# Four graph layers on one core: node stages by groups of seven blocks, block-diagonal weights, and four scatter tables in place of sixteen

## The chip, the cores and the metric

The kernel runs on one NeuronCore of a Trainium2 chip. The number that counts is device time in microseconds (us) of one execution; three executions were timed, and one more was recorded by the profiler. Engines are named as in the profile: PE (TensorE, matrix products and transposes; PEld its weight loads), DVE (VectorE), ACT (ScalarE), POOL (GpSimd, which here issues every indirect DMA), SP (SyncE, which issues the plain DMAs).

## What is computed

Four message-passing layers over 6250 nodes of 64 features and 200000 edges, each followed by a residual and a layer norm. Cut to what matters:

```python
x = layernorm(x + L0(x, edge_attr_64))        # one-head attention with edge features
x = layernorm(x + L1(x))                      # two dot-product attention layers, 4 heads, ELU between
x = layernorm(x + L2(x, edge_weight1))        # two spline convolutions, K = 2
x = layernorm(x + L3(x, node_vec))            # weighted gather and scatter, and the node's own row
# L0: alpha = edge softmax over dst; z = segment_sum(alpha * ([x[src], e] @ W_ne), dst)
#     out = relu([x, z] @ W_out)
# L2: msg = (1 - u) * (x @ W[0])[src] + u * (x @ W[1])[src]
#     out = segment_sum(msg, dst) / max(count, 1) + x @ lw + b, then relu
# L3: h = x @ W.T; out = segment_sum over edge_index[0] = src of (h * node_vec)[dst], plus its own row
```

The edges are sorted by `dst`. In the first three layers the sum runs over `dst`, so messages of neighbouring edges meet in neighbouring nodes. In the last layer it runs over `src`, in no order: it is a true scatter.

## The kernel before

**Tiling.** Nodes are 49 blocks of 128 (`BLOCKS`), and a group is `GB` = 7 blocks, so there are `GROUPS` = 7. A node array such as `xN`, `hN` or `linN` is 128 partitions x 49 x 64. Edges are tiles of 128, 8 tiles to a chunk (`CH`), 202 chunks in all (`CHUNKS`), so a pass takes 202 x 8 = 1616 tiles.

**A layer's stages.** First a node stage: `project` multiplies the node features by the layer's weights, and SP writes the result to a table in DRAM. Then the gather pass: for each chunk SP loads a block of indices (`load_idx`), POOL issues eight indirect DMAs (L532) that fetch 128 table rows each into a slot, and PE, DVE and ACT turn the rows into sums over `dst` by one-hot products that gather in the PSUM tile `acc`. There are five such passes (`PASSES`): one "ef", two "dot", two "spline". The attention passes use 16 slots, the spline ones 4. The last layer has a scatter stage in place of a gather pass: per chunk POOL issues eight indirect DMAs that add rows to tables in DRAM (L550). DRAM holds 16 such tables (`TABLES`, `sums_d`), one for each scatter of two chunks, and they are added up at the end. They are cleared by 32 DMAs that SP issues when the preparation is done (L389, L390).

**How `project` works.** It is spread over three engines, with a loop over the seven groups in each. ACT copies the group's rows to `tmpP` (L585). PE transposes the 7 blocks one by one (L714, 64 features to 64 partitions), ACT copies the result to `xT` (L588, L589), PE multiplies block by block with contraction over 64 partitions (L721, two instructions each in the profile, as these are fp32), and DVE copies the product out of PSUM (`evac_ef`, `evac_dot`, `evac_spline`, `evac_out`, `evac_sum`). There is one PSUM region for the transposes and one for the products. SP's loop issues the table write of a group when its copy is done (L404, semaphore `p_ev`), and waits for all seven writes to land (`n_tab`) before it loads the first indices for POOL.

**Around it.** `divide` and `layer_norm` are single DVE instructions over all 49 blocks (3136 columns), one after the other. `link` makes each wait for the one before. The root of the variance is ACT's (L597). In the first layer's output stage a product with 128 features (`rhsO`, node and aggregate side by side) follows. In the spline layers the product has 192 columns a block: two for the table and `x @ lw`, which DVE puts in `linN`. After a spline pass DVE first copies the sums from PSUM to `accS` (L1308). In the scatter stage PE forms the rows of a chunk (L885, L896), ACT copies them (L661, L670), and DVE works out the keys (L1375 to L1391), which wait for the scatters of the chunk two before, since `idxb` and `sums_out` have two buffers.

**What sets the order.** Nothing is scheduled automatically: every engine has its own program, in the order of the code, and semaphores join them. `Tally` counts what a semaphore must have reached, `hold` is an empty instruction behind a wait.

## Time and profile before

| | |
|---|---|
| device time, median of 3 | 14133.25 us (14127.66 to 14133.47) |
| the profiled execution | 14128.73 us, its span 14126.9 us |
| PE, PEld busy | 8859.6 us (63%), 8399.4 us (59%) |
| DVE, ACT busy | 6155.5 us (44%), 1097.9 us (8%) |
| POOL busy | 10172.8 us (72%) |
| granted TensorE clock, mean | 0.522 |
| chain that ended last: POOL, "issue" | 63%, 22% |
| DMA moved | 876.77 MB, 62 GB/s on average |

The span is the time from the first to the last recorded instruction. Busy time is what the engine's instructions lasted. On POOL a part of the time between two indirect DMAs is not counted as busy; it appears as idle time with the releaser "issue", which means that the engine waited for nothing that the profile shows. The chain that ended last is followed back from the end, and is POOL for the greater part.

### The profile page before, as it was taken

The page shows a single profiled execution, that of the slowest core. Times are in us where ns is not written, and L with a number is a line of the kernel's source. Part 1 is how long each engine was busy: PE and PEld are TensorE (multiplying, and loading weights), DVE is VectorE, ACT ScalarE, POOL GpSimd, SP SyncE. Part 2 cuts the span into 40 slices and gives each one's busy share as a digit, 9 for nine tenths or more (in the row PEclk, how much of TensorE's full clock was granted, in tenths as well). Part 3 has the DMA queues.
Part 4 walks back from the last instruction along what each step waited for, and adds up shares of the span by engine and source line. Part 5 has one row for each costly group of instructions (what it writes and reads, how often), then busy time and mean ns, then how long its engine had stood idle before and what let it go on. Part 6 is the DMA issues. An engine that isn't in the chain of part 4 may idle for free.

```text
span 14126.9 us, 168527 instructions
## 1 busy us (share of the span) xinstructions
PE 8859.6 (63%) x41027; PEld 8399.4 (59%) x41028; DVE 6155.5 (44%) x11244; ACT 1097.9 (8%) x2759; POOL 10172.8 (72%) x9743
## 2 busy tenths in 40 slices
PE   2666656677776577767677776677776544444442
PEld 2565555576676576766666666666666444444442
DVE  2444444455555455555333333333334333333334
ACT  1222221000000000000000000000000000000000
POOL 4777773777774777775677776677776688888885
PEclk9555555555555555555555555555555555555555
DMA  5333431222222222221222222222222444454455
GB/s 141 76 75 77 90 82 34 47 57 55 51 50 41 50 50 55 56 52 36 53 53 53 53 53 48 55 53 53 53 53 46 70 70 70 71 71 71 71 71 113
DMA packets 950725, 876.77 MB, mean 62 GB/s; under 512 B 566035, under 2 KB 686945, under 8 KB 946523
## 3 DMA queue, kind: packets, MB, share of 16 engines
q0 software_dynamic: 492512, 429.29, 21.2%
q1 hardware_dynamic: 458107, 446.49, 11.1%
q14 instruction: 91, 0.75, 0.0%
q8 instruction: 15, 0.25, 0.0%
HBM read 779.90 MB, written 95.10 MB: 62 GB/s over the span
## 4 chain that ended last, share of the span: by engine, by line
POOL 63%; issue 22%; PE 6%; DMA 5%; DVE 3%; SPq 0%; ACT 0%; POOLq 0%; DVEq 0%; ACTq 0%
POOL ring L532 36%; POOL linN L532 12%; POOL sums L550 11%; DMA sums<-ring,idxb 4%; POOL hN L532 4%; PE acc L746 2%; PE acc L721 1%; PE acc L885 1%; PE acc L896 1%; PE acc L817 0%; PE acc L714 0%; DMA big<-sums 0%; DVE hot L1137 0%; DVE idxb L1391 0%; POOL big L519 0%
## 5 line engine op out<-in xcount | busy, mean ns | idle before, releaser
L532 POOL DMA_INDIRECT ring<-tabS,idxb x3232 | 3049.1, 943 | 1248.7 <-issue 984.2
L532 POOL DMA_INDIRECT ring<-tab,idxb x2496 | 2366.9, 948 | 1224.5 <-issue 759.8
L550 POOL DMA_INDIRECT sums<-ring,idxb x1616 | 2492.8, 1543 | 606.4 <-issue 425.3
L1143 DVE TENSOR_TENSOR hot<-sm,relC 128x1024 f32<-128x1024 f32 x1010 | 1236.4, 1224 | 3411.8 <-PE acc L761 2501.9
L757 PE MATMUL acc<-ring,hot 128*128 128x65 f32 x6464 | 1483.3, 421 | 1202.8 <-DMA ring<-tabS,idxb 1202.8
L757 PEld LDWEIGHTS acc<-ring,hot 128*128 128x128 f32 x6464 | 1409.2, 330 | 1278.0 <-issue 1278.0
L746 PEld LDWEIGHTS acc<-msg,hot 128*128 128x128 f32 x9696 | 1967.9, 317 | 177.2 <-issue 176.6
L746 PE MATMUL acc<-msg,hot 128*128 128x68 f32 (+1 forms) x9696 | 1990.5, 404 | 130.0 <-DVE msg L1273 119.5
L532 POOL DMA_INDIRECT linN<-tab,idxb x1776 | 1675.7, 944 | 541.3 <-issue 541.3
L885 PE MATMUL acc<-dstN,hot 128*128 x3232 | 741.4, 424 | 1545.9 <-DVE hot L1137 1545.9
L817 PE MATMUL acc<-dstN,hot 128*128 x6464 | 1439.6, 423 | 430.8 <-DVE hot L1137 426.3
L817 PEld LDWEIGHTS acc<-dstN,hot 128*128 128x128 f32 x6464 | 1398.9, 331 | 484.6 <-issue 481.2
L885 PEld LDWEIGHTS acc<-dstN,hot 128*128 128x128 f32 x3232 | 704.5, 330 | 1582.7 <-issue 1582.7
L761 PE MATMUL acc<-ring,quads 128*128 128x64 f32 x6464 | 1461.2, 421 | 0.0
L761 PEld LDWEIGHTS acc<-ring,quads 128*128 128x128 f32 x6464 | 1427.3, 333 | 0.0
L1137 DVE TENSOR_TENSOR hot<-relrow,sm 128x1024 f32<-128x1024 bf16 (+1 forms) x808 | 982.5, 1220 | 542.5 <-DMA relrow<-rel_d 471.6
L1300 DVE TENSOR_SCALAR quads<-sm,relC,uC 128x128 f32<-128x128 f32 x3232 | 1063.0, 402 | 0.0
L804 PE MATMUL acc<-rhsE,hot 128*128 128x130 f32 x1616 | 483.3, 461 | 613.5 <-DVE quads L1157 439.3
L1391 DVE CAST idxb<-quads 128x8 int32<-128x8 f32 x202 | 36.9, 183 | 1682.8 <-DMA sums<-ring,idxb 1682.7
L804 PEld LDWEIGHTS acc<-rhsE,hot 128*128 128x128 f32 x1616 | 377.9, 324 | 638.9 <-DVE quads L1157 467.3
L896 PE MATMUL acc<-ring,big 128*128 128x64 f32 x3232 | 731.2, 421 | 0.0
L896 PEld LDWEIGHTS acc<-ring,big 128*128 128x128 f32 x3232 | 713.5, 333 | 0.0
(241 smaller groups left out, 6137.1 us busy)
## 6 DMA issues: line engine op xcount, KB each, us to landing
relrow<-rel_d SPq DMA_DIRECT2D x808, 256.0 KB
ring<-keyR_d SPq DMA_DIRECT2D x202, 512.0 KB, 4.9
efs<-eft_dram SPq DMA_DIRECT2D x202, 256.0 KB
ring<-tabS,idxb POOLq DMA_INDIRECT x3232
ring<-tab,idxb POOLq DMA_INDIRECT x2496, 2.4
linN<-tab,idxb POOLq DMA_INDIRECT x1776
sums<-ring,idxb POOLq DMA_INDIRECT x1616, 3.2
sums<-linN SPq DMA_DIRECT2D x16, 1568.0 KB, 17.5
```

Of the source, the lines that this page charges most:

```text
L532: pool.indirect_dma_start(slot(kind, j)[:, r, :], None, table, bass.IndirectOffsetOnAxis(ap=idxb[:, j, r:r + 1], axis=0)).then_inc(g_row[j ...
L550: pool.indirect_dma_start(sums_d[j * CH + r], bass.IndirectOffsetOnAxis(ap=idxb[:, j, r:r + 1], axis=0), sums_out[:, j, r * D:(r + 1) * D] ...
L746: ins = T.matmul(accF[:, ds(at[r], cols)], hot[:, j % 2, r * P:(r + 1) * P], rhs(r), start=False, stop=False)
L757: T.matmul(accF[:, ds(at[r], D + 1)], hot[:, j % 2, r * P:(r + 1) * P], z[:, r, 0:D + 1], start=False, stop=False)
L761: ins = T.matmul(accF[:, ds(at[r], D)], uhot[:, j % 2, r * P:(r + 1) * P], z[:, r, D + 1:ZW], start=False, stop=False)
L804: T.matmul(acc[:, g, q * 2 * ROWS:(q + 1) * 2 * ROWS], efP[:, j, g * (grp // 2) + q, :], rhsE[:, :, :].rearrange("p a w -> p (a w)"), star ...
L817: ins = T.matmul(d, hot[:, j % 2, st * P:(st + 1) * P], dstN[:, ds(o, D)], start=True, stop=True)
L885: ins = T.matmul(acc[:, j, r * D:(r + 1) * D], hot[:, j, r * P:(r + 1) * P], dstN[:, ds(o, D)], start=True, stop=True)
L896: ins = T.matmul(acc[:, 2 + j, r * D:(r + 1) * D], same[:, j, r * P:(r + 1) * P], h_edge[:, j, r * D:(r + 1) * D], start=True, stop=True)
L1137: V.tensor_tensor(to[:, j % 2, :], relrow[:, j % 2, :], rowS.to_broadcast([P, CH * P]), ALU.is_equal).then_inc(hot_rdy, 1)
L1143: V.tensor_tensor(hot[:, j % 2, :].rearrange("p (s n) -> p s n", n=P), iotaS.unsqueeze(1).to_broadcast([P, CH, P]), relC[:, ds(k0, CH)].un ...
L1300: ins = V.tensor_scalar(uhot[:, j, r * P:(r + 1) * P], iotaS, relC[:, ds(k + r, 1)], uC[:, ds(k + r, 1)], ALU.is_equal, ALU.mult)
```

## The change

- **Groups in the code of every engine.** The loops of `project` are unrolled and joined with the stage ahead of them. PE transposes two blocks at once (128 columns to 128 partitions) straight from `xN` or `hN`: four transposes a group, three pairs and one single. The transposes of group g + 1 stand ahead of the products of group g. `xT`, the PSUM bank of the transposes and that of the products have two buffers each.
- **Block-diagonal weights.** `w0`, `wX`, `wZ`, `wD`, `wT`, `wL` hold the weights twice, once for each half of the partitions with zeros beside them, so one product serves a pair of blocks. That takes 35 small loads in place of 24 at the start.
- **Evacuation.** ACT takes the products of the tables out of PSUM. DVE is left with the norm, the divisions and the sums, all by groups of 7 blocks (448 columns), as `norm_a` and `norm_b` around ACT's root.
- **Own rows.** `x @ W_out[0:64]` is done with the first table and added later from `dstN`. `x @ lw` of the spline layers is a second product behind the table's, followed by `own_rows` on DVE, both ahead of the pass's first sums. `means` reads PSUM directly.
- **Table writes.** SP loads the first indices ahead of the seven table writes, and POOL itself waits for the writes to land (`n_tab`).
- **Scatter tables.** Four in place of sixteen. A scatter of tile r goes to table r mod 4 and waits until the scatter before it on that table has landed. The final sum reads the four tables in pieces, a group at a time, and the norm and the output follow by groups.

The core of the diff:

```diff
-TABLES = 2 * CH
-ZW = 2 * D + 1
+TABLES = 4
+ZW = 2 * (D + 1)
...
-                tv = table.rearrange("(b p) w -> p b w", p=P)
-                with loop(sp, GROUPS, [(n_ev, 1), (tab, 16)]) as g:
-                    sp.wait_ge(p_ev, n_ev.next())
...
-                sp.wait_ge(n_tab, tab.v)
+                def write_table():
+                    tv = table.rearrange("(b p) w -> p b w", p=P)
+                    for g in range(GROUPS):
+                        sp.wait_ge(p_ev, n_ev.next())
+                        sp.dma_start(tv[:, g * GB:(g + 1) * GB, :], ...
...
+                pool.wait_ge(n_tab, n_rows.next(16 * GROUPS))
                 with loop(pool, CHUNKS // use, [(got[j], 16) for j in range(use)]):
...
-                        pool.indirect_dma_start(sums_d[j * CH + r],
+                        t = r % TABLES
+                        if not (first and j == 0 and r < TABLES):
+                            pool.wait_ge(w_tab[t], added[t].v)
+                            hold(pool)
+                        added[t].next(16)
+                        pool.indirect_dma_start(sums_d[t],
...
+            def transposes(src, g, fresh=True):
+                q = n_tp.next() - 1
+                if fresh:
+                    pe.wait_ge(p_src, n_src.next())
+                if q > 1:
+                    pe.wait_ge(p_xT, q - 1)
+                hold(pe)
+                for j in range(3):
+                    at = (g * GB + 2 * j) * D
+                    T.transpose(acc[:, q % 2, j * P:(j + 1) * P], src[:, at:at + 2 * D], ident[:, :])
+                at = (g * GB + GB - 1) * D
+                T.transpose(acc[0:D, q % 2, 3 * P:], src[:, at:at + D], ident[:, :]).then_inc(p_tp, 1)
+            def products(g, outs):
+                q = n_o.next() - 1
+                pe.wait_ge(p_xT, q + 1)
+                if q:
+                    pe.wait_ge(p_ev, q - (g > 0))
...
+            def project(src, outs, fresh=True):
+                transposes(src, 0, fresh)
+                for g in range(GROUPS):
+                    if g + 1 < GROUPS:
+                        transposes(src, g + 1, fresh)
+                    products(g, outs)
...
+            def norm_a(g, home):
+                mean, var = nodev[:, 0, blocks(g)], nodev[:, 1, blocks(g)]
+                xg, sq = x3[:, blocks(g), :], node_tmp(home, 1, g)
+                link(V.tensor_reduce(mean, xg, X, ALU.add))
+                link(V.tensor_scalar(mean, mean, 1.0 / D, None, ALU.mult))
+                link(V.tensor_tensor(xg, xg, bc(nodev[:, 0, :], g), ALU.subtract))
+                link(V.tensor_tensor(sq, xN[:, cols(g)], xN[:, cols(g)], ALU.mult))
+                link(V.tensor_reduce(var, sq.rearrange("p (b d) -> p b d", d=D), X, ALU.add))
                 V.tensor_scalar(var, var, 1.0 / D, LN_EPS, ALU.mult, ALU.add).then_inc(n_exp, 1)
+            def norm_b(g, done):
+                mean, sd = nodev[:, 0, blocks(g)], nodev[:, 2, blocks(g)]
                 v.wait_ge(n_expd, n_ex.next())
+                link(V.reciprocal(mean, sd))
+                V.tensor_tensor(x3[:, blocks(g), :], x3[:, blocks(g), :], bc(nodev[:, 0, :], g),
+                                ALU.mult).then_inc(done, 1)
...
+            own_rows(0)
+            linear()
+            spline_layer()
+            own_rows(1)
+            linear()
             v.sem_inc(k_free, 2)
+            last_layer()
...
+            for g in range(GROUPS):
+                v.wait_ge(t_ld[g], 16 * TABLES)
+                for table in sumsT:
+                    link(V.tensor_tensor(xN[:, cols(g)], xN[:, cols(g)], table[:, cols(g)], ALU.add))
+                norm_a(g, accS)
+                if g:
+                    norm_b(g - 1, o_rdy)
```

Three places where the order of an engine's instructions differs. The first is PE in the node stage ahead of the first spline pass, before the change: a loop of seven rounds, in which `ring` holds the copied and the transposed rows and `rhs` the weights.

```order
L714 MATMUL acc<-ident,ring 64x128 [waits p_tmp]
L714 MATMUL acc<-ident,ring 64x128 x6
L721 MATMUL acc<-rhs,ring 128x192 [waits p_ev,p_xT]
L721 MATMUL acc<-rhs,ring 128x192 x6
L67 REGISTER_ALU
L67 COMPARE_AND_BRANCH
```

The same place after: `xN` holds the rows, `msg` the transposed rows, `wT` the table's weights and `wL` those of the own rows.

```order
L833 MATMUL acc<-ident,xN 128x128 [waits p_src,p_xT]
L833 MATMUL acc<-ident,xN 128x128 x2
L835 MATMUL acc<-ident,xN 64x128
L851 MATMUL acc<-wT,msg 128x256 [waits p_xT,p_ev]
L851 MATMUL acc<-wT,msg 128x256 x2
L854 MATMUL acc<-wT,msg 128x128
...
L833 MATMUL acc<-ident,xN 128x128 [waits p_xT]
...
L851 MATMUL acc<-wL,msg 128x128 [waits p_xT,p_ev]
L851 MATMUL acc<-wL,msg 128x128 x2
L854 MATMUL acc<-wL,msg 128x64
```

Seven transposes and seven products of a group became four and four, and the 64 columns of the own rows moved out of the table's product into a second round over all groups.

The second is SP at the start of the first pass, before: the last of 32 zero writes to the scatter tables, then the table writes, then the indices.

```order
L389 DMA sums<-linN 128x3136
L390 DMA sums<-linN 128x64
L67 UNCONDITIONAL_BRANCH
L67 ISA
L404 ISA [waits p_ev]
L404 DMA tab<-big 128x7x65
L67 REGISTER_ALU
L67 COMPARE_AND_BRANCH
L423 DMA idxb<-idx_d 128x8 [waits n_tab,r_dve]
L423 DMA idxb<-idx_d 128x8 [waits r_dve] x7
```

And after, behind the last of 8 zero writes:

```order
L401 DMA sums<-linN 128x3136
L402 DMA sums<-linN 128x64
L435 DMA idxb<-idx_d 128x8 [waits r_dve] x8
L435 DMA idxb<-idx_d 128x8 [waits z_tab,r_dve]
L435 DMA idxb<-idx_d 128x8 [waits r_dve] x5
L448 TENSOR_LOAD rows
L448 ISA x2
L451 ISA [waits ef_rdy]
L451 DMA efs<-eft_dram 64x8x128
L416 DMA tab<-big 128x7x65 [waits p_ev] x7
```

The index loads and the first load of edge features stand ahead of the table writes, and no index load waits for `n_tab`.

The third is POOL in the scatter stage, one chunk. Before:

```order
L550 DMA sums_0<-ring,idxb 6400x64 [waits idx_rdy,out_rdy]
L550 DMA sums_1<-ring,idxb 6400x64
L550 DMA sums_2<-ring,idxb 6400x64
L550 DMA sums_3<-ring,idxb 6400x64
L550 DMA sums_4<-ring,idxb 6400x64
```

After:

```order
L582 ISA [waits idx_rdy,out_rdy]
L585 DMA sums_0<-ring,idxb 6400x64 [waits w_tab0]
L585 DMA sums_1<-ring,idxb 6400x64 [waits w_tab1]
L585 DMA sums_2<-ring,idxb 6400x64 [waits w_tab2]
L585 DMA sums_3<-ring,idxb 6400x64 [waits w_tab3]
L582 REGISTER_ALU
```

Every scatter has a wait of its own, where one wait stood ahead of eight.

## Rows read from the trace of the kernel before

**Rows 1.** Stretches, POOL: length, busy (instructions), granted clock, DMA share, GB/s.

```profile
200.40:2220.60 2020.20, 1527.94 (x1616) 0.56 0.38 79
11011.60:13997.20 2985.60, 2492.82 (x1616) 0.50 0.49 70
```

**Rows 2.** The same for node stages: PE, PEld, DVE, ACT, POOL busy, clock, DMA.

```profile
115.10:200.40 85.30, 34.23 (x147) 28.88 (x147) 11.01 (x26) 10.03 (x21) 0.00 (x0) 1.00 1.00 327
2299.10:2417.40 118.30, 67.62 (x294) 59.24 (x294) 40.85 (x35) 26.22 (x52) 0.02 (x1) 0.50 0.07 14
4515.70:4578.60 62.90, 34.19 (x147) 28.77 (x147) 23.27 (x25) 12.85 (x22) 0.03 (x1) 0.50 0.13 26
6683.60:6774.50 90.90, 48.32 (x154) 38.72 (x154) 47.09 (x68) 10.28 (x22) 0.04 (x1) 0.50 0.12 36
8805.00:8881.30 76.30, 48.32 (x154) 38.70 (x154) 33.03 (x59) 10.04 (x21) 0.02 (x1) 0.52 0.14 43
10912.50:11011.60 99.10, 46.38 (x204) 40.77 (x204) 52.28 (x44) 12.04 (x25) 0.00 (x0) 0.50 0.13 41
13997.20:14126.90 129.70, 0.00 (x0) 0.00 (x0) 77.98 (x26) 0.24 (x1) 0.00 (x0) 0.50 0.60 211
```

**Rows 3.** Instructions in time order: start, us, engine, line, count [idle before <-releaser].

```profile
2307.60 3.25 PE L721 MATMUL acc<-rhsO,ring 128*128 128x64 f32 x14 [1.06 <-ACT ring L589]
...
2313.39 3.25 PE L721 MATMUL acc<-rhsO,ring 128*128 128x64 f32 x14 [1.06 <-ACT ring L589]
...
2316.44 1.70 PE L714 MATMUL acc<-ident,ring 128*128 128x128 f32 x7
2316.79 0.62 DVE L1132 TENSOR_SCALAR big<-acc 128x448 f32 x1 [5.17 <-PE acc L721]
...
2318.66 0.48 ACT L589 COPY ring<-acc 128x384 f32<-128x384 f32 x1
2319.03 0.58 ACT L585 COPY ring<-xN 128x448 f32 x1
...
2364.46 0.47 DVE L1073 RECIPROCAL nodev<-nodev 128x49 f32<-128x49 f32 x1 [0.31 <-ACT nodev L597]
2364.96 3.43 DVE L1074 TENSOR_TENSOR xN<-xN,nodev 128x3136 f32<-128x3136 f32 x1
```

**Rows 4.** The same of PE, where products have 130 and 192 columns.

```profile
302.20 1.24 PE L804 MATMUL acc<-rhsE,hot 128*128 128x130 f32 x4 [7.49 <-DVE quads L1157]
303.23 0.29 PE L813 MATMUL acc<-dstN,hot 128*128 x4
...
8822.08 4.85 PE L721 MATMUL acc<-rhs,ring 64*128 64x192 f32 x14 [1.04 <-ACT ring L589]
8826.86 1.70 PE L714 MATMUL acc<-ident,ring 128*64 128x128 f32 x7
```

**Rows 5.** DMA issues by line: count, size of one, median us to landing.

```profile
tabS<-big SPq DMA_DIRECT2D x14, 451.5 KB, 4.2
tab<-big SPq DMA_DIRECT2D x14, 224.0 KB, 2.4
tab<-big SPq DMA_DIRECT2D x7, 227.5 KB, 11.2
```

**Rows 6.** Scatters by line and to landing; a chunk border; the keys' first one-hot.

```profile
L550 POOL DMA_INDIRECT sums<-ring,idxb x1616: 1542/1542/1617, 11011.6 to 13995.6; - x180
...
DMA to landing us min/median/max: 3.0/3.2/6.2
...
10995.16 1.22 DVE L1137 TENSOR_TENSOR hot<-relrow,sm 128x1024 f32<-128x1024 bf16 x1 [3.84 <-DMA relrow<-rel_d]
...
11026.49 1.54 POOL L550 DMA_INDIRECT sums<-ring,idxb  x1 [0.30 <-issue]
```

**Rows 7.** In time order, the end: SP's loads of the tables, DVE's first use.

```profile
13998.88 82.67 SPq L491 DMA_DIRECT2D big<-sums  x16
14005.30 1.79 DVE L1405 COPY hN<-big 128x3136 f32<-128x3136 f32 x1 [35.86 <-DMA big<-sums]
```

More of the change, by code:

```diff
@@ L448, in _ @@
                         load_tiles(0, 0)
+                    else:
+                        n_ev.next({1: GROUPS, 2: 0}[li])
+                    write_table()
+                    if li < 2:
+                        to, w_new = ((wX, w3t), (wZ, s_lw2))[li]
+                        for half, side in ((0, slice(0, D)), (1, slice(D, P))):
+                            sp.dma_start(to[side, half, :], w_new).then_inc(i_w2, 16)
                     rounds = (CHUNKS - lag) // use
@@ L463, in _ @@
                 else:
-                    with sp.Fori(0, CHUNKS // use) as i:
+                    for n in range(use):
+                        load_idx(n, n)
+                    write_table()
+                    n_ev.next(GROUPS)
+                    with sp.Fori(1, CHUNKS // use) as i:
                         for j in range(use):
@@ L540, in _, with scatter @@
             ready = Tally()
-            with loop(pool, CHUNKS // 2, [(ready, 2)]) as i:
+            added = [Tally() for _ in range(TABLES)]
+            def scatter(first):
                 for j in range(2):
@@ L591, in node_fn, with evac_spline @@
+            def evac_spline(g):
+                q = n_o.next() - 1
+                a.wait_ge(p_o, q + 1)
+                st = big[:, g * (GB * ZW):(g + 1) * (GB * ZW)].rearrange("p (b k w) -> p b k w", k=2, w=D + 1)
+                for lo, hi in ((0, 4), (4, GB)):
+                    o = acc[:, 2 + 2 * (q % 2) + lo // 4, 0:(hi - lo) * 2 * D]
+                    ins = A.copy(st[:, lo:hi, :, 0:D], o.rearrange("p (b k w) -> p b k w", k=2, w=D))
+                ins.then_inc(p_ev, 1)
             def node_fn(fn, count=1):
@@ L725, in offsets @@
+            one = lambda q: 2 + q % 2
+            two = lambda q: 4 + q % 2
+            wide = lambda q: 2 + 2 * (q % 2)
+            def project(src, outs, fresh=True):
+                transposes(src, 0, fresh)
+                for g in range(GROUPS):
+                    if g + 1 < GROUPS:
+                        transposes(src, g + 1, fresh)
+                    products(g, outs)
             def offsets(k):
@@ new lines, in dot_layer @@
+            def dot_layer():
+                ones_z = big[:, 0:BLOCKS * ZW].rearrange("p (b w) -> p b w", w=D + 1)[:, :, D:D + 1]
+                link(V.memset(ones_z, 1.0))
+                shares(4)
+                for g in range(GROUPS):
+                    link(divide(g, 4))
+                    link(V.tensor_tensor(xN[:, cols(g)], xN[:, cols(g)], hN[:, cols(g)], ALU.add))
+                    norm_a(g, ring)
+                    if g:
+                        norm_b(g - 1, p_src)
+                norm_b(GROUPS - 1, p_src)
+                n_o.next(GROUPS)
@@ new lines, in own_rows, with means @@
+            def own_rows(layer):
+                for g in range(GROUPS):
+                    q = n_o.next() - 1
+                    v.wait_ge(p_o, q + 1)
+                    V.tensor_tensor(l3[:, blocks(g), :], acc[:, 2 + q % 2, 0:GD].rearrange("p (b d) -> p b d", d=D),
+                                    biasS[:, layer:layer + 1, :].to_broadcast([P, GB, D]), ALU.add).then_inc(p_ev, 1)
+                v.wait_ge(p_ev, n_o.v)
+            def means():
+                for g in range(GROUPS):
+                    ins = V.tensor_tensor(h3[:, blocks(g), :],
+                                          acc[:, g, 0:GB * AC].rearrange("p (b c) -> p b c", c=AC)[:, :, 0:D],
+                                          bc(rcnt[:, :], g), ALU.mult)
+                link(ins)
+                v.sem_inc(acc_free, 1)
@@ new lines, in spline_layer @@
+            def spline_layer():
+                link(V.tensor_scalar(rcnt[:, :].rearrange("p (g b) -> p g b", b=GB),
+                                     acc[:, :, 0:GB * AC].rearrange("p g (b c) -> p g b c", c=AC)[:, :, :, D],
+                                     1.0, None, ALU.max))
+                link(V.reciprocal(rcnt[:, :], rcnt[:, :]))
+                means()
+                for g in range(GROUPS):
+                    V.tensor_tensor(hN[:, cols(g)], hN[:, cols(g)], linN[:, cols(g)], ALU.add).then_inc(p_src, 1)
+                n_o.next(GROUPS)
@@ L1364, in _ @@
             keyT = [Tally() for _ in range(2)]
[L1365 removed]
+            z = Tally()
             def keys(i, first):
```

465 lines of the change are left out of this document (253 added, 212 removed).

## The prediction

> **What bounds the kernel now.** I first read POOL stretch by stretch [rows 1]. A gather pass is 1616 indirect DMAs in about 2017 us, so 1.25 us for each. The scatter stage is 1616 more in 2985.6 us, 1.85 us each. In each such stretch the DMAs stand back to back and nothing holds POOL up. Five passes and the scatter give 13078 of the span's 14126.9 us. So PE, DVE and ACT inside those stretches don't matter, and what can be won lies between them. The second reading is the seven stretches that POOL waits out with node work [rows 2]: the first from the end of the preparation to the first gather, five from a pass's last accumulation to POOL's next DMA, the last from the last scatter to the end. They are 662.5 us in all, POOL idle, and no other engine busy for over two thirds of one. (The time from a pass's last gather to its last accumulation belongs to code that the change leaves alone.) Third, the order of time inside one of them [rows 3]: PE multiplies 7 blocks (14 instructions, 3.25 us), transposes the next 7 (1.70), ACT copies, PE multiplies again: a group starts every 5.8 us and the engines take turns. The layer norm goes over all 49 blocks at once at 3.4 us an instruction while PE waits.
>
> **What the change does to each stretch.** I rebuild each from the durations of like instructions, in groups of 7 blocks. PE: fp32 passes start every 3.05/14 = 0.22 us for 64 columns [rows 3], 1.03/4 = 0.26 for 130 and 4.78/14 = 0.34 for 192 [rows 4]; I take 0.25 for 128 and, on the line through the last two, 0.43 for 256 (between 0.34 and twice 0.26 = 0.52). A transpose is 1.70/7 = 0.24. So a group is now four transposes, 1.0 us (T), and three double products and a single one of two passes each (P): 6 x 0.25 + 2 x 0.22 = 1.9 us for a plain layer, 6 x 0.43 + 2 x 0.25 = 3.1 for the spline table. ACT: copies of 384 columns 0.48, of 448 0.58 (0.47 from start to start), so 0.8 for the transposed rows and 1.1 for an evacuation; both fit beside PE's 2.9 or 4.1 us. DVE: 448 columns cost 0.62 against 3.43 for 3136 [rows 3]; seven of them are 4.3, so cutting the norm up costs 0.9 us an operation. With 0.04 us from one chained operation to the next, a group of the norm with the two operations ahead of it (seven big ones and three small) takes 5.1.
>
> *The table's way out.* A 224 KB write lands in 2.4 us and a 451 KB one in 4.2 [rows 5]. The index loads go ahead of the table writes, so POOL starts on the last landing; the index load behind it is gone.
>
> *Preparation to first gather, 85.3 us now.* 32 zero writes stand ahead of the seven table writes in SP's queue, and these take 11.2 us to land in place of 2.4 [rows 5]. With four tables a quarter remains and is through before the first group is ready. What is late next is PE: 2 x 1.9 + 1.0 = 4.9 us a group with the own-row product, 7 x 4.9 = 34, with start, evacuation and landing 41.
>
> *After the edge-feature pass, 118.3 us.* The divisions and PE's first product take 6 us; then DVE's loop of 5.1 us is the limit. Six rounds bring it to 36.5, where group 6's sum frees the bank; the rest of that group's norm is 6 us and PE then has five products and three transposes left, 12.7; evacuation and landing 3.5. Sum 59.
>
> *After the first dot pass, 62.9 us.* The ELU takes DVE 2.1 us a group, PE 2.9: PE sets the pace. 5.5 us to the first rows, 22.5 on PE, 3.7 out: 32.
>
> *After the second, 90.9 us.* The norm on DVE, 2 + 7 x 5.1 + 0.3 = 38.2; PE is two groups behind then, because T of a group stands ahead of P of the one before: T, three P, about 10.5; out 5.3. 54.
>
> *Between the spline passes, 76.3 us.* The copy of 3.6 us to SBUF goes; means and first addition 5.4; PE 7 x 4.1 = 28.7; out 5.3: 39.5.
>
> *After the last pass, 99.1 us.* Means 4; DVE 39, with one more operation in four of the groups; PE's last three products and their scaling 8; then the keys' chain, 16.4 us from its first one-hot to the first scatter [rows 6], whose loads are already in: 67.
>
> *Tail, 129.7 us.* 16 tables of 1.57 MB arrive every 5.2 us (82.7 us of loads), and the norm follows alone. The first took 6.4 us [rows 7]. Now 6.4 MB come in pieces of four, the first by about 6.5 us. DVE is the limit: four additions and a norm, 6.5 us a group, 45.5; the output of the last group lands some 4 us later, as a write of twice its bytes does [rows 5]. 56.5.
>
> Together 41 + 59 + 32 + 54 + 39.5 + 67 + 56.5 = 349. For hand-overs between engines that no row isolates I add an estimate of 1.9 us a stretch (six of the 0.31 us that DVE waits for ACT's root [rows 3]), 13: **362 us in place of 662.5, a gain of 300.5**.
>
> *The scatter stage.* Each scatter now waits for the one four before it, on the same table. What is queued behind that wait on POOL is the whole rest of the stage. Four scatters are 4 x 1.848 = 7.39 us, and a scatter lands 3.0, 3.2 or at most 6.2 us after its start [rows 6]. So the wait finds its semaphore met by 1.2 us at worst. The wait instruction itself: at the border of two chunks POOL already has two waits and two empty instructions, and the gap there is 0.30 us as everywhere else [rows 6]. I take zero; the bounds are zero (it cannot gain, the DMAs are the same) and 0.02 us each, what rounding hides, 32 us. DVE and ACT wait on four semaphores where it was one, each a chunk ahead of POOL.
> The Trainium skill (DMA: Bandwidth & Descriptors, on the anatomy of a GpSimd DMA) puts a DMA at about 2.0 us plus bytes over 436 GB/s, mostly the receipt of the last write, and warns that it can be surprisingly long towards HBM. For 32 KB that is an estimate of 2.1 us, and the wait would be met 5.3 us early; the trace has 3.2 and a tail to 6.2, and the trace is used.
>
> *Splitting the norm.* The same skill speaks against it (VectorE: DVE Perf Modes, on the TRN2 errata): every instruction pays a fixed latency, so tiles should have 512 elements or more. Its (N + 151)/0.96 ns gives 624 ns for 448, as the row does; the four norm stretches lose 0.9 us an operation by either.
>
> *The own-row product behind the table.* 7 x 2.9 = 20 us of PE after each spline table, and about 3 for opening the banks, now beside POOL's first gathers. PE takes up chunk 0 some 21 us after POOL's start and frees it at 28; POOL has four slots of 10 us and needs the first again at 40, less 2.4 for the index (the shortest landing in [rows 5]). The cover is 10 us. PE then catches up: a chunk is 32 passes of 0.22 us or a little more, 7.3 us, against 10.
>
> **Rivals.** *No overlap within the groups:* if an engine's queue is written so that each still waits for the next, a group is 1.0 + 0.8 + 1.9 + 1.1 = 4.8 us plus hand-overs where I count 2.9. For: PE's transposes of a group wait for DVE ahead of a product that is ready. Against: the rows show every handed-over wait at 0.3 us or less. It costs 13 us in each of the six stretches with a projection, 80 in all: 13913.
> *The own-row cover fails:* 22 us at both spline passes come back, 44: 13877. For: DVE must evacuate before it can make one-hots. Against: the slack of 10 us.
> *The scatter wait bites a little:* register arithmetic and the wait show on POOL at 0.02 to 0.1 us each: 32 to 160 us, 13865 to 13993.
> *Slower than before:* with all read-modify-writes on four tables, landings could grow. From 7.39 us on POOL stands still, a quarter of the excess per scatter; 300.5/1608 = 0.187 us each, so a landing of 8.1 us is the point from which it decides. At 8.5 us it is 0.28 x 1608 = 446 us: 14279. Against: the worst landing of 1616 is 6.2, and at 3.2 us a landing fewer than two scatters are under way at once, whatever the number of tables.
>
> **How the numbers follow.** The profiled execution took 14128.7 us (span 14126.9), the median of the runs is 14133.25; the gain taken off the median is 13832.8. Chances: forecast 0.69, no overlap 0.12, cover fails 0.08, wait bites a little 0.08, slower 0.03. Each stretch of the forecast may miss by 5 us, 35 together, so 13798 is the low end; the high end takes in the first two rivals: 13795 to 13925. Outside lie the slow rival, half of the small wait and a tenth of the forecast, 0.14. Faster by over 0.2% (28 us, about what a measurement of this kernel can tell from no change) 0.95, within it 0.02, slower 0.03.
>
> **What would show it.** Right: six POOL stretches of 2017 and 2986 us as before; between them about 43, 61, 34, 56, 41, 69 and 58 us; scatters 1.848 us apart; POOL released by the table's landing, not by an index load. Wrong: idle POOL before a scatter with a DMA as releaser; POOL waiting for an index about 40 us into a spline pass; PE waiting for ACT in every group. The clock granted in the stretches is 0.50 to 0.52 behind the first [rows 2] (the 1.2 GHz level), and I let it be.

## The result, and the profile after

The kernel after takes **13806.56 us**, median of 4 runs (13801.08 to 13812.93), beside 14133.17 us before on the same chip: 326.6 us less, ratio 0.977 with a 95% interval of 0.9753 to 0.9787. The forecast was 13832.8 us in a range of 13795 to 13925. The span of the profiled execution fell from 14126.9 to 13799.2 us, by 327.7.

The stretches of POOL in the kernel after, which answer to [rows 1] (POOL busy, granted clock, DMA share, GB/s):

```profile
161.90:2182.30 2020.40, 1528.10 (x1616) 0.52 0.39 78
...
8658.70:10675.70 2017.00, 1524.71 (x1616) 0.50 0.26 54
10754.30:13743.40 2989.10, 2495.85 (x1616) 0.50 0.49 70
```

And the seven node stretches, as [rows 2] (PE, PEld, DVE, ACT, POOL busy, clock, DMA share, GB/s):

```profile
114.60:161.90 47.30, 26.23 (x140) 22.38 (x140) 6.30 (x15) 13.75 (x43) 0.00 (x0) 0.68 0.96 197
2256.30:2311.00 54.70, 34.79 (x168) 29.21 (x168) 40.55 (x81) 18.60 (x51) 0.00 (x0) 0.66 0.15 31
4412.30:4438.80 26.50, 13.95 (x84) 11.77 (x84) 18.45 (x32) 14.13 (x35) 0.02 (x1) 0.76 0.35 68
6544.00:6595.80 51.80, 28.09 (x131) 21.14 (x132) 37.43 (x78) 14.74 (x44) 0.03 (x1) 0.74 0.24 63
8627.40:8658.70 31.30, 25.12 (x138) 19.74 (x139) 10.33 (x20) 13.76 (x38) 0.03 (x1) 0.86 0.54 105
10690.40:10754.30 63.90, 31.93 (x140) 28.81 (x141) 54.96 (x107) 7.65 (x24) 0.04 (x1) 0.55 0.16 50
13743.40:13799.20 55.80, 0.00 (x0) 0.00 (x0) 41.87 (x84) 1.46 (x7) 0.00 (x0) 0.50 0.47 145
```

They are 331.3 us in all, where they were 662.5 and where the forecast had 362. That is 331.2 gained. The scatter stage gives 3.5 back, and the gather passes did not change beyond tenths. The difference, 327.7, is that of the spans. So the place of the gain was right, and the forecast fell short by 31 us inside it. By stretch, forecast to measured: 43 to 47.3, 61 to 54.7, 34 to 26.5, 56 to 51.8, 41 to 31.3, 69 to 63.9, 58 to 55.8.

The granted clock in these rows is 0.55 to 0.86 where PE works, and it was 0.50 to 0.52 before, behind the first stretch. PE between the spline passes shows what that is (start, us, line, count, idle before):

```profile
8634.83 2.07 PE L851 MATMUL acc<-wT,msg 128*128 128x256 f32 x6
...
8636.83 0.49 PE L854 MATMUL acc<-wT,msg 64*128 64x128 f32 x2
8637.25 0.55 PE L833 MATMUL acc<-ident,hN 128*128 128x128 f32 x3
...
8637.74 1.46 PE L851 MATMUL acc<-wT,msg 128*128 128x256 f32 x6
```

The first six passes of 256 columns start 2.00/6 = 0.33 us apart, the next ones 1.39/6 = 0.23. From there on a group takes 2.30 us (transposes at 8639.54 and again at 8641.84); I had 4.1. DVE did what was forecast: a group of the norm starts every 4.99 us (5.1 forecast), one of the tail every 6.31 (6.5).

The scatters (the source line's view):

```profile
L585 POOL DMA_INDIRECT sums<-ring,idxb x1616: 1541/1542/4617, 10754.3 to 13741.8; - x180
...
DMA to landing us min/median/max: 3.0/3.2/6.6
```

They are 1.850 us apart (1.848 before), and one lasts 4.62 us, which alone is 3.1 of the 3.5 us lost.

### The profile page after: what moved, and what is told of

Its sections match the earlier page's. It is cut to its first block, busy times and chain, and to the rows that moved or that the text cites. A ratio compares the mean times of both kernels' runs of the same rounds, so it can differ in the third digit from the quotient of the medians.

```text
span 13799.2 us, 170261 instructions
## 1 busy us (share of the span) xinstructions
PE 8756.7 (63%) x40810; PEld 8310.4 (60%) x40811; DVE 6095.7 (44%) x11407; ACT 1100.9 (8%) x2838; POOL 10176.4 (74%) x9743
## 4 chain that ended last, share of the span: by engine, by line
POOL 63%; issue 23%; DMA 7%; PE 4%; DVE 2%; POOLq 0%; ACT 0%; DVEq 0%; ACTq 0%; SPq 0%
POOL ring L558 37%; POOL linN L558 12%; POOL sums L585 10%; DMA sums<-ring,idxb 7%; POOL hN L558 4%; PE acc L891 2%; PE acc L967 0%; PE acc L851 0%; POOL big L544 0%; DMA efs<-eft_dram 0%; POOLq L322 0%; PE acc L882 0%; DVE accS L1516 0%; DMA tab<-big 0%; PE acc L1033 0%
```

## The experiments

Times move by up to 15 us between chips and runs with nothing changed. In three of the profiles below each gather pass is 4 us longer (2020.9 against 2016.9 for a spline pass), and the last addition of an attention pass ends anywhere from 74 to 84 us behind its last gather. So I read small effects from the stretches of each trace, cut as above, and give the time beside them.

**Does the overlap carry the gain, or the clock?**

```diff
-                transposes(src, 0, fresh)
                 for g in range(GROUPS):
-                    if g + 1 < GROUPS:
-                        transposes(src, g + 1, fresh)
+                    transposes(src, g, fresh)
                     products(g, outs)
```

> The changed kernel, but PE takes transposes, product, transposes, product: the transposes of group g+1 no longer stand ahead of the product of group g. The result does not change. Between them a group then costs transposes + ACT's copy of the rows (0.63 us for two of them and a hand-over, 1.1) + product. Theory A (the granted clock of a stretch with projections follows how closely PE is kept at work, and rose to 2.4 GHz behind the change because the groups overlap): the clock of these stretches falls back to 0.50 to 0.55, a plain group takes 1.1 + 1.1 + 1.9 = 4.1 us where it takes 2.05 now, a spline group 1.1 + 1.1 + 2.4 = 4.6 where it takes 2.3: the stretch after the first dot pass 26.5 -> 40, between the spline passes 31.3 -> 47, the preparation 46.8 -> 50 to 55, the three with a norm +1 to +5 each: in all +40 to +50 us, 13847 to 13857. Theory B (the clock rises with any projection written in pairs): 0.6 + 1.1 + 1.2 = 2.9 and 0.6 + 1.1 + 1.9 = 3.6 us a group, +6 and +9, in all +25 to +30: 13832 to 13837. The prediction's rival priced the missing overlap at 80 us: 13887.

Measured: 13840.53 us, 34 more than the kernel after (40 by the differences to the kernel before on either chip). Its stretches behind the first dot pass and between the spline passes, and PE in the former:

```profile
4440.90:4479.80 38.90, 23.00 (x84) 17.59 (x84) 18.49 (x33) 14.06 (x35) 0.01 (x1) 0.50 0.23 47
...
8662.10:8699.60 37.50, 24.12 (x112) 16.69 (x112) 9.54 (x18) 11.96 (x33) 0.00 (x0) 0.90 0.29 88
```

```profile
4452.69 1.62 PE L851 MATMUL acc<-wD,msg 128*128 128x128 f32 x6 [0.81 <-ACT msg L623]
...
4456.78 1.62 PE L851 MATMUL acc<-wD,msg 128*128 128x128 f32 x6 [0.81 <-ACT msg L623]
```

A group takes 4.09 us there, as theory A had it, and the stretch 38.9 in place of 26.5. Between the spline passes A was wrong: its clock stays up (a group takes 3.36 us, 3.6 by B) and the stretch grows by 6.2 us, nearer to B's 9 than to A's 16. The time lies between the two theories. The other changes are +5.4 (preparation), +12.2 (behind the ef pass), -1.2 and +1.6 (behind the second dot pass and behind the last pass, where DVE's norm sets the pace and PE's order costs next to nothing). So my 13 us per stretch for a missing overlap, 80 in all, were far too much for four stretches. In the other two the size came out by luck: I had no change of clock in it, and the next run shows that more than half of the 12.4 us behind the first dot pass is the clock.

The next run keeps that order and the waits, and only gives PE something to do while it waits.

```diff
                     transposes(src, g, fresh)
+                    for _ in range(10 if fill[0] else 0):
+                        T.matmul(sm[:, 144:256], zeroW[:, :], zeroM[:, 0:112], start=True, stop=True)
                     products(g, outs)
```

> The kernel without overlap (e1) with 10 small bf16 products (112 columns, zeros, about 0.1 us each at 1.2 GHz) between the transposes and the product of each group, while PE waits for ACT's copy, in the stretches behind the ef pass, behind the first dot pass and between the spline passes. They compute nothing and change neither the order nor what waits for what. Theory A (overlap and clock are two things, and the clock follows PE's activity): behind the first dot pass, where e1 took 38.9 us at a granted 0.50, the clock rises and a group takes 0.6 + 1.1 + 1.2 = 2.9 to 3.1 us: 31 to 34 us; behind the ef pass 66.9 -> 58 to 62; between the spline passes, where e1 stood at 0.90 already, 37.6 stays; in all 13828. Theory B (only the overlap itself shortens the stretch, or small products don't move the clock): 39 to 41 us at 0.50, 67 to 69 us, 13841 to 13845.

Measured: 13825.48 us. Its two stretches behind the ef pass and the first dot pass, and PE in the latter:

```profile
2267.60:2328.30 60.70, 42.35 (x308) 36.52 (x308) 40.64 (x81) 18.60 (x51) 0.00 (x0) 0.72 0.14 29
4433.20:4464.80 31.60, 19.02 (x154) 16.41 (x154) 18.46 (x33) 14.08 (x35) 0.04 (x1) 0.77 0.30 63
```

```profile
4447.66 0.91 PE L851 MATMUL acc<-wD,msg 128*128 128x128 f32 x6 [0.32 <-ACT msg L623]
...
4450.34 0.91 PE L851 MATMUL acc<-wD,msg 128*128 128x128 f32 x6 [0.32 <-ACT msg L623]
```

66.9 became 60.7 and 38.9 became 31.6, with zeros multiplied in the gaps; a group went from 4.09 to 2.68 us, and the same six passes from 1.62 to 0.91. Between the spline passes nothing changed (37.2). So behind the first dot pass the step from 38.9 to 26.5 splits into 7.3 us for the clock and 5.1 for the overlap. How exact that is, two more traces tell: in the kernel after, the passes of this stretch run fast from the second group on; in a second trace of the same kernel (e9, below) from the third, and the stretch is 27.0; in e12, whose edits don't touch this stretch, from the fifth, and it is 29.4. So up to 3 us of such a stretch hang on when the clock rises, less than the 7.3. The Trainium skill (TensorE: Matmul & The Clock Gate, on what is actually happening) says that PE is throttled by default and that its recent activity releases it; e1 and e10 agree behind the first dot pass.

A third run puts 56 such products ahead of the first transposes of each stretch behind a pass.

```diff
+                if fresh and n_tp.v:
+                    for _ in range(56):
+                        T.matmul(sm[:, 144:256], zeroW[:, :], zeroM[:, 0:112], start=True, stop=True)
                 transposes(src, 0, fresh)
```

> The changed kernel with 56 small bf16 products (112 columns, zeros, into a bank that nobody reads) ahead of the first transposes of each stretch with projections behind a pass, where PE otherwise stands still for 5 to 10 us. They compute nothing. Theory A (the granted clock follows PE's recent activity): it stands at 2.4 GHz for the first transposes and products already, where now the first group of the stretch between the spline passes runs at 1.2 (0.345 us for a pass of 256 columns, later 0.24): 31.3 -> 29 us there, 26.5 -> 25 after the first dot pass, nothing where DVE's norm sets the pace; in all -3 to -5 us, 13802. Theory B (the clock rises for another reason, or after a fixed time in the stretch): no change of the first group, 13806; and slower by some us where the fillers end later than DVE's first group.

Measured: 13804.65 us, no difference that the time can tell. In the trace the first passes between the spline passes run fast at once:

```profile
8619.45 3.76 PE L866 MATMUL sm<-zeroM,zeroW 128*128 128x112 bf16 x56
8625.17 0.52 PE L833 MATMUL acc<-ident,hN 128*128 128x128 f32 x3 [1.96 <-DVE hN L1340]
...
8626.62 1.53 PE L851 MATMUL acc<-wT,msg 128*128 128x256 f32 x6 [0.29 <-ACT msg L623]
```

1.53 us for six where it was 2.07, and the stretch is 29.5 (31.3 and 32.0 in the two traces without the products). The seven are 323.9 together. Behind the first dot pass, where DVE's ELU of 2.05 us a group holds PE up, it is 27.4 where A had 25, and nothing is won. Theory A holds for the clock between the spline passes, and the gain is at the edge of what can be seen.

**The own-row product.**

```diff
-                    project((xN, hN)[li - 3], [(wT[:, li - 3, :, :], wide)])
                     if li == 4:
                         pe.wait_ge(i_w2, 16 * 4)
-                    project((xN, hN)[li - 3], [((wL, wZ)[li - 3][:, :, :], one)], False)
+                        project(hN, [(wZ[:, :, :], one)])
+                    project((xN, hN)[li - 3], [(wT[:, li - 3, :, :], wide)], li == 3)
+                    if li == 3:
+                        project(xN, [(wL[:, :, :], one)], False)
```

> The changed kernel with the own-row product of the second spline layer (7 groups of transposes and a product) put back ahead of its table; the first spline layer stays as changed. The result does not change. The stretch between the spline passes (31.3 us) grows by that work, nothing else moves. Theory A (PE is at 2.4 GHz there, a group of this product takes 1.61 us in the trace): +11.3 us, stretch 42.6, time 13818. Theory B (my forecast's price, 2.9 us a group at 1.2 GHz, and the opening of the banks): +22, 53 us, 13829. Theory C (the move is not free where it stands now, POOL or PE pays for it inside the pass): the pass of 2017.0 us gets shorter by what it had cost; A and B expect 2016.7 to 2017.0.

Measured: 13813.75 us; the stretch 42.5 us, and the pass behind it as before:

```profile
8630.20:8672.70 42.50, 30.96 (x175) 24.09 (x175) 20.16 (x41) 15.16 (x42) 0.03 (x1) 0.90 0.31 77
...
8672.70:10689.60 2016.90, 1524.59 (x1616) 0.50 0.25 54
```

11.2 us, theory A to a tenth. The move is worth half of what I had for it, since the work itself costs half at the higher clock, and it costs nothing in the pass. The cover holds.

**What four tables cost, and what fewer would.**

```diff
-TABLES = 4
+TABLES = 2
-                for table in sumsT:
+                for table in sumsT[:TABLES]:
```

> The changed kernel with two scatter tables in place of four; the result does not change. Each scatter waits for the one two before it, which started 3.70 us earlier. Theory A (landings have a tail: in the trace of the changed kernel half of the 1616 take 3.2 us, but a quarter 4.1 or more, a tenth 5.3 or more, and every one over 3.70 holds POOL up): replaying the 1616 landings with this rule gives 356 us of waiting, 381 with 0.1 us of hand-over; two additions of 0.65 us less in each of seven groups of the tail give back 9 us, and half as many zero writes up to 5: 13806 + 345 = about 14150, slower than both kernels' difference allows. The POOL row of the scatters then names DMA as the releaser in some 25% of them. Theory B (the median landing of 3.2 us decides, it lies under 3.70): no waiting, only the shorter tail: 13792.

Measured: 14481.44 us, 675 more than with four. The stage took 3688.6 us, 699.5 more, where the replay of the landings had 356 to 381. In the trace's semaphore events the landing of a scatter and the start of the one that waits for it lie 0.73 us apart (0.82 at most in nine of ten of the 955 that were late). I had counted 0.1 at most. With 0.73 the same replay gives 672. A median landing of 3.2 us then ends at 3.93, so even the ordinary scatter is late for a distance of 3.70:

```profile
11202.07 1.54 POOL L585 DMA_INDIRECT sums<-ring,idxb  x1 [0.49 <-issue]
...
11206.03 1.54 POOL L585 DMA_INDIRECT sums<-ring,idxb  x1 [0.48 <-issue]
11210.72 1.54 POOL L585 DMA_INDIRECT sums<-ring,idxb  x1 [3.15 <-DMA sums<-ring,idxb]
```

(0.30 is the gap without a wait.) With one table the waiting is everything:

> One scatter table; the result does not change. Each scatter waits for the one just before it. Theory A (from the landing of a scatter to the start of the DMA that waits for it POOL takes 0.73 us, as with two tables): replaying the 1616 landings of the changed kernel (mean 3.70 us) gives 4177 us more than its 2983, a stage of 7160 us and 4.43 us from start to start; less 6 us in the tail and some in the preparation: about 17960. Theory B (0.73 us is what the wait costs only where another DMA is under way): at 0.1 us of hand-over 3159 more, 16950; at none 2998, 16790.

Measured: 17268.57 us, and 6486.9 us for the stage in place of 7160. The handover was 0.73 us again, in more than nine of ten scatters; what I had wrong is that the landings stay as long. They shrank to a mean of 3.26 us from 3.70, since fewer of them fall on SP's loads: in the kernel after, the 51% of the scatters in whose first 3 us no packet of SP's loads starts land after 3.17 us on average and the others after 4.26, and with one table it is 87% that have none. And 3.26 + 0.73 = 3.99 is the distance measured (4.02):

```profile
L585 POOL DMA_INDIRECT sums<-ring,idxb x1616: 1541/1541/4322, 10750.1 to 17235.5; - x180
...
  DMA sums<-ring,idxb: 3631.4, 1480
```

So theory A holds in its mechanism and misses by a tenth in its sum. The time lies nearer to B's 16950, but B's handover of 0.1 us is not what the trace shows.

**The table part alone, on the kernel before.** 16 tables become four with the per-scatter wait; the tail stays as it was, and so does every node stage.

```diff
-TABLES = 2 * CH
+TABLES = 4
-                        pool.indirect_dma_start(sums_d[j * CH + r],
+                        t = r % TABLES
+                        if not (first and j == 0 and r < TABLES):
+                            pool.wait_ge(w_tab[t], added[t].v)
+                        pool.indirect_dma_start(sums_d[t],
```

> The kernel before with the scatter part of the change alone: four tables in place of 16, each scatter waits for the one four before it, the tail's loop over whole tables is left as it was and runs four times. The result does not change. Theory A (each part of the change is worth what its stretch shows): twelve tables less in the tail at 82.67/16 = 5.17 us each, 62 us, 129.7 -> 68; in the preparation only 8 of 32 zero writes stand ahead of the table writes, 85.3 -> 50 to 60; the scatters stay 1.850 us apart, +3 at most; the five other stretches stay at 118, 63, 91, 76 and 99: about 14127 - 90 = 14037, so that the node pipeline is worth the other 235 of 327. Theory B (the long landings of the first stage come from somewhere else): preparation stays at 75 to 85, 14060 to 14065.

Measured: 14030.71 us, 99.4 less than before on that chip.

```profile
115.50:167.30 51.80, 34.21 (x147) 28.87 (x147) 10.98 (x26) 10.04 (x21) 0.00 (x0) 0.50 0.47 158
2268.40:2386.80 118.40, 67.61 (x294) 59.23 (x294) 40.85 (x35) 26.24 (x52) 0.00 (x0) 0.50 0.07 14
...
13991.90:14053.00 61.10, 0.00 (x0) 0.00 (x0) 36.88 (x14) 0.24 (x1) 0.05 (x1) 0.50 0.40 132
```

The preparation lost 33.5 us and the tail 68.6, the other five stretches stayed within 0.5. So of 327 us, 99 come from the number of tables, and the 227 that are left are put down to the node pipeline, which no run has alone. The finer tail (loads by pieces, a norm by groups) is worth only 61.1 - 55.8 = 5.3 us of it. These rows also warn of the clock column: in the first stretch it says 0.50 here and 1.00 in [rows 2], while PE was busy 34.21 and 34.23 us with the same 147 instructions. I go by the instructions' durations.

**The preparation, 47.3 where 41 to 43 was forecast.** In the kernel after SP issues the first table write at 138.52 us, 14 us after ACT had the first group out of PSUM (124.2):

```profile
121.66 1.26 SPq L402 DMA_DIRECT2D sums<-linN  x1
123.03 13.63 SPq L435 DMA_DIRECT2D idxb<-idx_d  x14
137.75 0.71 SPq L451 DMA_DIRECT2D efs<-eft_dram  x1
138.52 11.34 SPq L416 DMA_DIRECT2D tab<-big  x7
```

Ahead of it stand eight zero writes, 14 index loads and, between the eighth and the ninth of these, the wait for the zeros (they lie in `linN`, which becomes a gather slot). The wait is the smaller part. The last zeros land at 133.49; the ninth index load starts at 133.57, 1.5 us behind the end of the eighth. What takes long is the issue of the first eight, while the zeros are under way. Here they are in this kernel (first fence) and in the run below, where no zero write stands ahead of them (second):

```profile
123.03 9.02 SPq L435 DMA_DIRECT2D idxb<-idx_d  x8
```

```profile
116.44 3.67 SPq L431 DMA_DIRECT2D idxb<-idx_d  x8
```

```diff
-            for t in range(TABLES):
-                tv = sums_d[t].rearrange("(p b) d -> p (b d)", p=P)
-                sp.dma_start(tv[:, 0:BLOCKS * D], linN[:, :]).then_inc(z_tab, 16)
-                sp.dma_start(tv[:, BLOCKS * D:SB * D], linN[:, 0:D]).then_inc(z_tab, 16)
...
                     write_table()
+                    if kind == "ef":
+                        for t in range(TABLES):
...
+                        sp.wait_ge(z_tab, 16 * 2 * TABLES)
+                        for n in range(8, lag):
+                            load_idx(n, n)
```

> The changed kernel with its 8 zero writes moved in SP's queue behind the seven writes of the first gather table; the wait for them and the last six index loads of that stage move behind them. The result does not change. Theory A (the preparation took 47.3 us where the forecast had 43 since SP was held until 138.5 us by zero writes and by the wait for them ahead of the ninth index load, while PE's last group was evacuated at 144, and the table writes then shared the DMA engines with 6.4 MB of zeros): first gather at 144 + 3 = 147 to 150 us, not 162: -12 to -15 us, 13793. The zeros are then written beside the first gathers, of which eight chunks (80 us) have their index loads. Theory B (the wait for zeros only moves: SP holds the edge loads of the pass until 6.4 MB have landed): the first pass grows by what the stage lost, 13806.

Measured: 13793.96 us. The stretch:

```profile
115.40:146.10 30.70, 22.09 (x140) 18.83 (x140) 5.44 (x12) 13.57 (x43) 0.00 (x0) 0.83 0.40 98
```

16.6 us less. The first table write is issued at 123.94 in place of 138.52, and most of the gain is that. In the kernel after, the seven writes are issued within 9 us and land one after the other, 2.4 to 3.3 us apart, from 144.9 to 161.0 (median 11.0 us from issue to landing), so nothing of the late start is made up; here they are issued as the groups come, and land after 3.7 to 4.5 us (median 3.9). No run separates the wait from the zero writes themselves. POOL's pass took the same 4 us more as every pass of that trace, so theory B falls.

**Is DVE the limit of the norm stretches?** The square goes to ACT (`ACT.Square`), and DVE does `norm_b` of the group before in the meantime:

```diff
-                link(V.tensor_tensor(xg, xg, bc(nodev[:, 0, :], g), ALU.subtract))
-                link(V.tensor_tensor(sq, xN[:, cols(g)], xN[:, cols(g)], ALU.mult))
+                V.tensor_tensor(xg, xg, bc(nodev[:, 0, :], g), ALU.subtract).then_inc(n_exp, 1)
+                if g:
+                    norm_b(g - 1, done)
+                v.wait_ge(n_expd, n_ex.next())
```

> The changed kernel with the square of the norm (one of DVE's seven large operations of a group, 0.65 us from start to start) done by ACT, while DVE finishes the norm of the group before. The result does not change. Theory A (DVE sets the pace of the three stretches with a norm and of the tail, ACT and PE have room): 7 x 0.65 = 4.6 us less in each, less some 0.3 us for the first group's hand-over: 54.7 -> 50.5, 51.8 -> 47.5, 64.0 -> 60, 55.9 -> 51.5, in all -16 to -18: 13790. Theory B (the hand-overs to ACT and back, 0.3 us and more each, and ACT's queue, where copies for PE stand in the way, eat it): no change or up to 5 us slower, 13806 to 13811.

Measured: 13797.79 us; the four stretches 50.8, 49.1, 57.7 and 50.7, together 16 to 18 less than in the two traces of the unaltered kernel:

```profile
10710.90:10768.60 57.70, 29.82 (x140) 26.75 (x140) 50.01 (x99) 11.72 (x31) 0.00 (x0) 0.56 0.19 55
13759.50:13810.20 50.70, 0.00 (x0) 0.00 (x0) 37.07 (x77) 5.51 (x14) 0.04 (x1) 0.50 0.51 159
```

DVE sets the pace there, theory A; the time shows only half of it (9 us, or 6 by the differences to the kernel before on either chip), and the trace is one with the longer passes.

**A version that beats both.** First the three together:

> The three together: zero writes behind the first table, squares on ACT, fillers ahead of the transposes. The result does not change. If each holds alone and they lie in different places, the sum of their gains, 13 + 17 + 4: about 13773. If the fillers matter only where PE set the pace, 13776. If the squares on ACT delay the copies for PE, 13785 to 13795.

Measured: 13770.54 us. The fillers add nothing to the other two (302.4 us of stretches against 297.6 without them, below). Then without them, with the last long addition cut up, beside the unaltered kernel on one chip:

```diff
-            link(V.tensor_tensor(x4, x4, own, ALU.add))
+            for g in range(GROUPS):
+                ins = V.tensor_tensor(x4[:, g], x4[:, g], own[:, g], ALU.add)
+            link(ins)
```

> Zero writes behind the first table and squares on ACT, as in e6 and e7, no fillers, and the own rows' addition at the end of the key loop (3.42 us on DVE, 128x3136) in seven pieces of 448. The result does not change. Theory A (a scatter that starts on POOL while that addition runs on DVE is held until it ends: 4.62 us in place of 1.54, in each of the five traces with this code): no single scatter takes over 2.3 us and the stage loses those 3 us. Theory B (the pieces stand back to back and hold it just as long): 4.6 us again. Time: the node stretches as in e6 and e7, 28 us below the changed kernel on the same chip, 31 with the shorter scatter.

> The changed kernel unaltered, on the chip of the other three, so that small differences are taken on one chip. Expected 13806 +- 8.

Measured: **13773.52 us** (13768.23 to 13776.79) beside 13809.76 (13792.44 to 13812.42) for the unaltered one: 36 us less where 28 to 31 were expected, ratio to the kernel before 0.975 (0.9736 to 0.9763) beside 0.9773 (0.976 to 0.9787). And the scatter of 4.6 us is gone, as theory A had it; the scatter stage is 2.5 us shorter than in the unaltered kernel's trace on that chip. In the kernel after (first fence) it started 0.22 us after DVE's addition had started, and ended 1.4 us after its end; in this one (second) two scatters take 0.3 us more each:

```profile
13712.64 3.42 DVE L1604 TENSOR_TENSOR xN<-xN,dstN 128x3136 f32<-128x3136 f32 x1
13712.86 4.62 POOL L585 DMA_INDIRECT sums<-ring,idxb  x1 [0.30 <-issue]
```

```profile
13693.75 3.84 DVE L1605 TENSOR_TENSOR xN<-xN,dstN 128x448 f32<-128x448 f32 x7
13693.94 1.85 POOL L587 DMA_INDIRECT sums<-ring,idxb  x1 [0.31 <-issue]
13696.10 1.84 POOL L587 DMA_INDIRECT sums<-ring,idxb  x1 [0.30 <-issue]
```

## Why the prediction was right, and where it was off

- **What bounds the kernel, and where the gain lies:** right. Passes and scatters are as long as they were; the seven stretches gave 331.2 us, the scatters took 3.5 back, and the spans differ by the 327.7 that are left.
- **PE's price of a group:** mis-sized, and the main error. "The clock granted in the stretches is 0.50 to 0.52 behind the first [...], and I let it be." The plain group of 2.9 us was right at that clock (2294.22 to 2297.16 in the trace after, 2.94), but it fell to 1.62 at the end of the same stretch. The spline group was counted at 4.1 and took 2.30: the pass of 256 columns costs 0.33 at 1.2 GHz and not 0.43, and 0.23 at 2.4. These are the 9.7 us too many between the spline passes and the 7.5 behind the first dot pass, where now the ELU on DVE (2.05 us a group) sets the pace, not PE. (The 22.5 us on PE that the forecast has there are 2.2 more than its 7 x 2.9.)
- **DVE's prices:** right, 4.99 and 6.31 us a group for 5.1 and 6.5. e7 shows that they are the limit.
- **The 1.9 us for hand-overs in each stretch, 13 in all:** too much. In the tail, where no PE is at work, 56.5 was forecast without them, 58 with them, and 55.8 came. In the other stretches no run tells them from the clock.
- **"A quarter remains and is through before the first group is ready":** wrong, the only stretch that was too short in the forecast (41 without the hand-overs, 47.3). The first group was out of PSUM at 124.2, and the last zeros landed at 133.5. I put at nothing what the zero writes do to the index loads that the change moved between them and the table writes: SP took 9.0 us to issue eight of them and not 3.7, and waited 1.5 us more for the zeros, so the first table write went out at 138.5. e6 gives 16.6 us for moving the zero writes and the wait together.
- **The scatter wait at zero:** right in its sum (3.5 us, 3.1 of it one scatter beside DVE's addition), wrong in its margin. "Met by 1.2 us at worst" left out the 0.73 us between a landing and the start on POOL. The longest landing in the two traces of the unaltered kernel is 6.6 and 6.9 us; 6.9 + 0.73 is past the 7.39 of four scatters. So the kernel after met it with 0.1 us to spare, and in the second trace one scatter started 0.73 us behind the landing it waited for. The point from which the slower rival decides was not a landing of 8.1 us but of 7.4 to 7.5.
- **Rivals:** the missing overlap would have cost 34 to 40 us and not 80 (e1), and part of that is clock, which the rival did not have; the lost cover 11 and not 22 between the spline passes (e2; the other place was not tried).

Left open: why the stretch between the spline passes of e1 rose to 2.4 GHz and the same stretch of the kernel before, with single blocks over 64 partitions, did not, though PE stood still there for only 1.04 us of a group of 7.5 [rows 4], and in e1 for 0.8 of 3.4. So PE's idle time alone does not tell the two apart. No run isolates the shape of the products.

## What to carry to other kernels

A stretch in which engines take turns can be paid twice, by the waits and by TensorE's lower clock (5.1 and 7.3 us behind the first dot pass), so price it at both levels of the clock before adding up. When a DMA waits for an earlier one on the same queue, compare the distance with the landing's tail plus the handover on that engine, not with its median: four tables were enough and two cost 700 us. And when a block of loads is moved ahead of writes in one queue, count how long the queue takes to issue it beside what is still under way: eight index loads took 9.0 us behind zero writes, and 3.7 without them.

## What the runs showed of the hardware

- From the landing of a scatter to the start of the indirect DMA on POOL that waits for it: 0.73 us, with one table and with two.
- Landings of a 32 KB scatter: median 3.2 us, but a quarter take 4.1 or more, a tenth 5.3, the longest 6.6 (6.9 in the second trace of the same kernel); with one table, when they are spread out, a tenth 3.6 or more.
- Zero products in bf16 raised the granted clock for fp32 products behind them: 1.62 to 0.91 us for six passes of 128 columns behind ten a group (0.11 us each at first, 0.07 once the clock was up), 2.07 to 1.53 for six of 256 behind 56 of 0.07 us.
- The granted clock rose at the second, the third or the fifth group of the same stretch, in three traces with the same code there, and the stretch took 26.5, 27.0 or 29.4 us.
- A scatter that started 0.1 to 0.5 us into the fp32 addition of 3136 columns on DVE, with both inputs in SBUF, took 4.3 to 4.7 us in place of 1.54, in all eleven traces of kernels with the uncut addition, and ended 1.4 us behind it; with the addition cut into seven, two scatters took 0.3 us more each. In the kernel after, 352 scatters start during a DVE operation of 1024 columns that has one input in PSUM (L1575, L1582), and but for the stage's first (1.62) they take 1.54 to 1.56 us. The Trainium skill (SBUF — State Buffer, on who interferes with whom) says that a DVE instruction with two SBUF inputs contends with a GpSimd instruction that reads SBUF, and one with at most one SBUF input, outside the 2-port modes, does not; the trace agrees, as a scatter reads its offsets from `idxb`. The same section tells of a probe in which `tensor_tensor` did not stall a DMA; here it did, and the measurement decides.
